# A vision-tower layer on eight cores: panel preparation moved later in attention, and one root ahead of a low part

## The edit

In the fill of the attention units, keyed by (unit, quarter), `low 8` moves from (2,2) to (3,1), `split 9` from (2,2) to (3,0), `low 9` from (3,0) to (3,2), `sums 8` from (2,1) to (2,3) and `sums 9` from (3,1) to (3,3). At the end of attention `low 10` moves behind `ms 2`, so that GpSimd takes the root of tile 2 before the low part of panel 10. No operation is added or removed.

```diff
-        (2, 0): [("oc", 0), ("split", 8)], (2, 1): [("q", 7), ("sums", 8)], (2, 2): [("low", 8), ("split", 9)], (2, 3): [("oc", 1)],
-        (3, 0): o(0, 0, 0) + [("low", 9)], (3, 1): o(0, 0, 1) + [("sums", 9)], (3, 2): [("oc", 2)],
-        (3, 3): o(0, 0, 2),
+        (2, 0): [("oc", 0), ("split", 8)], (2, 1): [("q", 7)], (2, 3): [("oc", 1), ("sums", 8)],
+        (3, 0): o(0, 0, 0) + [("split", 9)], (3, 1): o(0, 0, 1) + [("low", 8)], (3, 2): [("oc", 2), ("low", 9)],
+        (3, 3): o(0, 0, 2) + [("sums", 9)],
...
-        (8, 2): o(2, 1, 2) + y(1)[1:] + [("split", 10), ("low", 10)], (8, 3): o(2, 1, 3) + [("ms", 2)] + o(3, 0, 0),
+        (8, 2): o(2, 1, 2) + y(1)[1:] + [("split", 10)], (8, 3): o(2, 1, 3) + [("ms", 2), ("low", 10)] + o(3, 0, 0),
```

## The program it belongs to

```python
h = _L0_tok_ref(log_dt, Lambda, x, 1024)          # state-space kernel: 128 tokens x 1024 per batch item
h = concatenate([cls_tok for each item, h], axis=1)  # 129 tokens
h = h + attn(layernorm(h), wq, wk, wv, wo)
h = h + einsum('bsi,oi->bso', layernorm(h), sum_k(alphas * bases))
...
# attn: 32 heads of 32, 8 key heads, rotary, causal; float32
scores = einsum("bhqd,bhkd->bhqk", q, k) / sqrt(32)
attn   = softmax(where(allowed, scores, NEG))
out    = einsum("bhqk,bhkd->bhqd", attn, v)
return out.transpose(0, 2, 1, 3).reshape(b, s, 1024) @ wo.T
```

## The kernel as it stood

| | |
|---|---|
| median of 2 runs | 320.2 us (319.26 to 321.13) |
| the profiled execution's own time | 319.45 us |
| span of its slowest core (core 4) | 317.5 us, cores 314.6 to 317.5 |
| PE busy | 264.9 us, 83% of the span |
| VectorE (DVE) busy | 206.9 us, 65% |
| ScalarE (ACT) busy | 163.5 us, 52% |
| GpSimd (POOL) busy | 152.8 us, 48% |
| chain that ended last, PE's share | 65% |
| chain that ended last, DVE, POOL, ACT | 10%, 9%, 6% |

### Profiler output for the unedited kernel

The page is one execution under the profiler, slowest core; times in us unless marked ns, Lnnn a source line. Parts: engine busy times, 40 slices in busy tenths (PEclk is TensorE's granted clock), DMA queues, the critical chain, the costliest instruction groups (busy, mean ns, idle before and its releaser), DMA issues.

```text
span 317.5 us, 7669 instructions; the slowest of 8 cores (314.6 to 317.5 us)
## 1 busy us (share of the span) xinstructions
PE 264.9 (83%) x3084; PEld 238.7 (75%) x3084; DVE 206.9 (65%) x373; ACT 163.5 (52%) x446; POOL 152.8 (48%) x127
## 2 busy tenths in 40 slices
PE   0086439676699999999998599999999989999996
PEld 0086438565599988997877378877887879999996
DVE  0999978799854644376959977896897654321111
ACT  2899806187615040047868768877987624300000
POOL 3568999999710475831596672000010437660000
PEclk9998556799789999999999989999999999999999
DMA  4968989775691483301133033000000030511111
GB/s 121 367 133 302 331 285 252 224 250 128 132 275 58 144 255 133 134 0 63 72 132 134 10 123 135 2 2 0 3 3 0 2 132 2 182 38 50 35 50 52
DMA packets 17203, 37.66 MB, mean 119 GB/s; under 512 B 9840, under 2 KB 12432, under 8 KB 13840
## 3 DMA queue, kind: packets, MB, share of 16 engines
q1 hardware_dynamic: 15872, 28.76, 30.2%
q0 software_dynamic: 1152, 8.39, 7.4%
q10 hardware_dynamic: 144, 0.02, 0.0%
HBM read 24.57 MB, written 8.40 MB: 104 GB/s over the span
## 4 chain that ended last, share of the span: by engine, by line
PE 65%; DVE 10%; POOL 9%; ACT 6%; issue 5%; DMA 5%; DVEq 0%; ACTq 0%; POOLq 0%
PE pI L1318 35%; PE pS L1318 16%; PE pT L1423 4%; PE pS L1412 2%; PE pO L1440 2%; DMA logdt<-in_log_dt 2%; POOL work L416 2%; POOL after_queries L1053 2%; DMA wfs<-x_tok 2%; POOL C L385 1%; ACT pr L1139 1%; PE pI L1352 1%; POOL work L417 1%; DMA x_tok<-xk 1%; PE pW L718 1%
## 5 line engine op out<-in xcount | busy, mean ns | idle before, releaser
L1139 ACT ACTIVATE pr<-pr,top 128x128 f32<-128x128 f32 x128 | 49.5, 394 | 22.7 <-DVE top L1264 22.7
L1318 PE MATMUL pI<-w,th 128*128 128x256 f32 x208 | 39.2, 288 | 1.3 <-DVE x L1303 1.2
L698 PE MATMUL pW<-pick,base 128*128 128x32 bf16 x768 | 21.3, 184 | 21.9 <-POOL pick L367 17.1
L698 PEld LDWEIGHTS pW<-pick,base 128*128 128x128 bf16 x768 | 20.6, 102 | 22.5 <-POOL pick L367 17.2
L1303 DVE TENSOR_TENSOR x<-pI,x 128x256 f32<-128x256 f32 x37 | 15.6, 420 | 31.5 <-PE pI L1318 31.5
L718 PE MATMUL pW<-work 128*64 128x64 f32 x512 | 21.2, 244 | 17.1 <-DVE work L680 8.3
L1318 PEld LDWEIGHTS pI<-w,th 128*128 128x128 f32 x208 | 32.2, 191 | 2.5 <-DVE x L1303 1.5
L718 PEld LDWEIGHTS pW<-work 128*64 128x64 f32 x512 | 19.2, 156 | 18.8 <-issue 17.5
L1091 POOL TENSOR_TENSOR rs<-rs,rope 128x512 f32<-128x512 f32 x9 | 15.5, 1723 | 33.2 <-DVE rs L1205 19.1
L1318 PE MATMUL pI<-w,tl 128*128 128x256 f32 x104 | 29.4, 282 | 0.0
L1318 PE MATMUL pI<-wh,th 128*128 128x256 f32 x96 | 28.9, 301 | 0.0
(11 more groups left out here) (245 smaller groups left out, 776.0 us busy)
## 6 DMA issues: line engine op xcount, KB each, us to landing
stage<-in_panels SPq DMA_DIRECT2D x10, 1024.0 KB, 6.7
base<-in_bases POOLq DMA_DIRECT2D x8, 1024.0 KB, 9.6
wf<-wfs SPq DMA_DIRECT2D x4, 1024.0 KB, 7.7
stage<-wf SPq DMA_DIRECT2D x4, 1024.0 KB, 6.0
x<-x_tok SPq DMA_DIRECT2D x4, 512.0 KB, 11.5
out_tokens<-x SPq DMA_DIRECT2D x16, 128.0 KB, 1.9
x_tok<-xk SPq DMA_DIRECT2D x10, 128.0 KB, 4.0
wfs<-x_tok SPq DMA_DIRECT2D x2, 512.0 KB, 4.2
```

Source lines behind the costliest of these rows:

```text
L698: last = nc.tensor.matmul(pW[n % 2 if n < LATE else 1][:, i, OB * b:OB * (b + 1)], base[n % NBASE][:, b, P * i:P * (i + 1)], pick[:, NPART ...
L1139: last = nc.scalar.activation(v, v, ACT.Exp, scale=-1.0, bias=top[par][:, 4 * j + m:4 * j + m + 1], accum_out=sums[par][:, 4 * j + m:4 * j ...
L1318: last = nc.tensor.matmul(out, lhs(a, i), rhs(b, i), start=(i == blocks.start and k == 0), stop=(i == blocks.stop - 1 and k == 2))
```

## A guess before measuring

TensorE sets the end, so only its idle time and slowed stretches can give time back. Unit 3's start keeps 2.2 of some 3.3 us, attention's end gives 1.3: 3.5 us, from 320.2 to 316.7 us, range 314.6 to 319.2.

## On the chip

Run time went down by 1.4%.

The changed kernel took 315.5 us (median of 11 runs, 313.8 to 316.4) and the kernel before, beside it, 319.7 us (10 runs): a ratio of 0.986, with a 95% interval of 0.984 to 0.989. By that ratio it is 4.3 us less, between 3.4 and 5.3 us.

What follows compares the result with a forecast made beforehand.

Steps and rivals of the forecast that it cites:

- The wait ahead of unit 1's product with V: Unit 3's start: with panel 8's low part later, ScalarE's copy runs some 2.8 us earlier and TensorE's 2.29 us idle goes.
- Moving the sums changes nothing: Unit 3's start: later sums of panel 8 gain or cost nothing, as GpSimd has no other step in between.
- The clock: Right behind that idle time: TensorE's granted clock of 0.66 for 5 us loses 1.7 us, about 1 us expected back.
- What is given back: Unit 3: moved ScalarE and VectorE work leaves unit 2's copy only 1.5 to 2 us earlier, keeping 2.2 of 3.3 us.
- The end of attention: Tile 2's root ahead of low part 10: TensorE's 1.34 us idle goes whole, low part still in time, 1.3 us gained.
- The strongest way to the other side: GpSimd's late low part 9 and sums, about 9 us, delay unit 3's reciprocals; TensorE's clock falls again: about 322 us.

## Afterwards

### Why the prediction was right in its sum, and which steps missed

The main cause: VectorE's low part of output panel 8 stood ahead of the low part of unit 0's result, which ScalarE's copy and then TensorE's product of unit 1 with V wait for, and the idle time that this made also brought TensorE's clock down. Moved behind the second output product, it let unit 1's product with V start 2.5 us after unit 3's scores instead of 4.7 us, and the clock stayed up, so that the way from that product to unit 4's scores took 9.6 us instead of 10.4 to 11.5 us. The attention lines of the diff alone gave 317.6 us against 320.5 us before; with the same lines but this low part in its old place the kernel took 320.9 us. The root ahead of GpSimd's low part of the first feed-forward panel brought the rest: alone, 318.8 against 320.5 us.

The prediction gave 316.7 us, 3.5 us less; the kernel took 315.5 us, 4.3 us less than the 319.7 us beside it by the ratio of the runs, with an interval of 3.4 to 5.3 us.

- **The wait ahead of unit 1's product with V.** Forecast: the copy some 2.8 us earlier, and the 2.29 us of idle time gone. Measured: the copy 2.3 us earlier after unit 3's scores (1.7 us behind them instead of 4.0 us), the product 2.2 us earlier, and 0.70 us of idle time left. The queue behind the low part was read rightly, and the product moved by nearly what was forecast, but not by that idle time alone: 1.6 us of it went, and with it a wait of 0.62 us just ahead, of TensorE's transposes for ScalarE, which the prediction does not name. What was missed beside that is a neighbour: with the low part gone, the low part of unit 0's result meets GpSimd's sums of panel 8, and takes 1.75 us instead of 0.74 us. "Moving the sums changes nothing" was right for GpSimd's order and wrong as a reason to leave them out of the sum. With those additions cut short, the operation took 0.75 us, unit 3's scores came 0.7 us earlier, and the product followed them after 1.7 us. The Trainium skill, "SBUF — State Buffer", section "SBUF: two separate sides", says that an operation of VectorE with two inputs in the state buffer and an operation of GpSimd that reads it share one pair of ports, and that whichever starts first keeps the pair for its whole instruction. These durations agree with it: the 1.75 us ended 0.55 us after GpSimd's sums, which had started before it.
- **The clock.** Forecast: about 1 us back, as less idle time goes ahead. The mechanism is shown: with 16 spare transposes in the idle time and nothing else changed, the clock fell on no core, and the way from the product to unit 4's scores took 9.0 us where it had taken 10.4 to 11.5 us, though TensorE did more. The size was too small, since it kept part of the loss and was read from one core. There 0.66 over 5 us made 1.7 us lost (5 x 0.34), of which 1.5 us came back (10.5 - 9.0), as the clock did not fall at all. On five of the eight cores the lower level lasted about twice as long, and the fall cost 2.5 us (11.5 - 9.0).
- **What is given back.** Forecast: 1.1 us of 3.3 us, by ScalarE, which now carries the high part of panel 9 in its busiest stretch, and by VectorE's low part of panel 8 ahead of the last score quarter, both through ScalarE's copy for unit 2, read as 1.5 to 2 us earlier. The size is about right, the path only in part. Measured: 0.6 us up to unit 4's scores (9.6 us against 9.0 us) and 0.6 us in the next unit (13.6 us against 13.0 us); the copy for unit 2 came 2.1 us earlier after unit 3's scores on three cores and 3.1 us on five. With ScalarE's high part back in its old place and the low part late, both stretches stayed at 9.6 and 13.6 us, so the late low part holds both by itself.
  - The first 0.6 us is not that copy but the first output product of panel 8, which the forecast does not name: it starts at 188.14 us in the changed kernel, and the low part that it reads ends at 188.04 us. ScalarE's load is real there, as TensorE's wait for its copy of transposes just ahead grew from 0.56 to 1.02 us, but taking it away gains nothing while the low part is late.
  - The second 0.6 us is the late low part's alone: with only this part back in its old place the stretch took 13.0 us again. The timeline shows the way. The low part of unit 1's result now stands behind it on VectorE, ScalarE's copy for unit 2 waits 1.08 us for that one, and eight exponentials later TensorE's transposes wait 0.41 us for ScalarE, a wait that the kernel before does not have.
- **The end of attention.** Forecast: 1.3 us, and no cost for the later low part. Measured: 1.4 us between unit 7's product with V and the end (65.1 us before, 63.7 us after, 63.6 us with this part alone). The normalisation, now beside GpSimd's low part, took 1.71 us instead of 0.81 us, and TensorE still did not wait for it.
- **The strongest way to the other side**, late sums and a late low part on GpSimd holding up unit 3's reciprocals and bringing the clock down again, did not come: those steps ran in one row of 9.4 us, GpSimd took unit 3's reciprocals 1.0 us after they were ready, TensorE did not wait for them, and no core's clock fell.

Term by term, forecast against measured: the wait 2.3 and 2.2 us, the clock 1.0 against 1.5 us on three cores and 2.5 us on five, given back 1.1 and 1.2 us, the end 1.3 and 1.4 us. So what the sum lacks is the clock. That the wait and the amount given back met their sizes, though each was made up in part of other waits than forecast, is partly luck.

### What to carry to other kernels

An operation that nobody needs yet can hold a chain of three engines just by its place in one engine's order; look for its first reader and put it as late as that reader allows, but ahead of that moment, and look again at what stands behind it there: here 1.2 us came back, 0.6 us where the reader caught up with it and 0.6 us in the next unit. Count an idle stretch of TensorE twice, once for itself and once for the clock behind it, and read the clock on every core, not only on the slowest. Before moving VectorE's work, see what GpSimd does at the new time.

### What the runs showed of the hardware

- The granted clock fell from its upper to its lower level (2.4 to 1.2 GHz) on all eight cores behind 2.3 us of idle time and several shorter waits. Work whose result nobody reads, 1.91 us of transposes, kept it up on all eight cores, and saved 1.6 us. The Trainium skill, "TensorE: Matmul & The Clock Gate", section "Part 1: The HAM clock gate", gives these same two levels, and the rows agree with a granted clock of 1.00 and 0.50.
- The same program does not fall alike everywhere. In the kernel with the root part alone, six cores fell and two did not, with equal work and equal waits: 9.0 us or up to 11.5 us for one stretch. Stretches of one of the two that did not, core 1:

```profile
176.00:181.00 5.00, 2.08 (x40) 1.14 (x32) 4.97 (x5) 2.67 (x8) 2.71 (x3) 1.00 0.14 41
181.00:187.00 6.00, 5.44 (x42) 4.34 (x39) 5.28 (x12) 4.82 (x20) 5.53 (x6) 1.00 0.34 142
```

- Operations of VectorE that read two tiles in the state buffer, or normalise one, ran about 1 us longer where they started while an operation of GpSimd was under way: 1.75 us against 0.74 us, 1.64 against 0.69 us, 1.71 against 0.81 us, and the low part of panel 8 took 3.35 us against 2.28 us.
